# Second attention of a vision tower: one Newton step and the second queries change their places

**Profiler page.** How to read it: one execution, slowest core, us unless ns; L and a number is a source line. 1 busy time by engine, 2 the same in 40 slices (tenths; PEclk the granted TensorE clock), 3 DMA queues, 4 the chain that set the end, 5 groups by cost and what they waited for, 6 DMA issues and landing times.

```text
span 2268.0 us, 45737 instructions
## 1 busy us (share of the span) xinstructions
PE 2115.6 (93%) x17072; PEld 1603.7 (71%) x17072; DVE 1491.0 (66%) x2529; ACT 1248.3 (55%) x2695; POOL 478.1 (21%) x806
## 2 busy tenths in 40 slices
PE   6999999999999999999999999998998888887697
PEld 4777777777777787777777777765555656655465
DVE  5666666666666667666666666766666666775375
ACT  3555555555555555555555555545654477777565
POOL 3100000100100100010010011016675244454433
PEclk9999999999999999999999999999999698998699
DMA  3000000000000000000000000000000000000000
GB/s 102 3 3 2 4 2 3 3 2 3 4 2 3 2 4 3 2 4 3 2 4 2 3 4 2 1 1 1 2 1 1 1 2 2 2 2 2 1 9 13
DMA packets 58209, 12.17 MB, mean 5 GB/s; under 512 B 55183, under 2 KB 56911, under 8 KB 57807
## 3 DMA queue, kind: packets, MB, share of 16 engines
q1 hardware_dynamic: 58063, 10.15, 2.6%
HBM read 9.09 MB, written 1.05 MB: 4 GB/s over the span
## 4 chain that ended last, share of the span: by engine, by line
PE 73%; issue 9%; POOL 8%; ACT 6%; DVE 4%; SPq 0%; DMA 0%; POOLq 0%; DVEq 0%; ACTq 0%
PE bank L980 21%; PE bank L973 15%; PE bank L975 14%; PE bank L965 6%; ACT p_sc L1756 3%; PE bank L957 2%; PE bank L1253 2%; PE bank L1336 1%; POOL p_sc L750 1%; PE bank L1350 1%; PE bank L1165 1%; PE bank L1337 1%; PE bank L1268 1%; PE bank L1295 1%; POOL p_sc L811 1%
## 5 line engine op out<-in xcount | busy, mean ns | idle before, releaser
L2001 DVE SCALAR_TENSOR_TENSOR prod_bd<-bank,neg_b,abar 128x450 f32<-128x450 f32 x684 | 468.4, 685 | 437.7 <-PE bank L980 425.7
L1530 ACT ACTIVATE ah_sb<-bank 128x450 f32<-128x450 f32 x684 | 373.8, 546 | 629.2 <-PE bank L975 629.0
L980 PE MATMUL bank<-ah_sb,w_s 128*128 128x450 f32 x1368 | 627.7, 540 | 0.0
L973 PEld LDWEIGHTS bank<-mix,h_sb 128*128 128x128 f32 x2736 | 465.0, 189 | 192.4 <-issue 177.9
L973 PE MATMUL bank<-mix,h_sb 128*128 128x150 f32 x2736 | 580.1, 293 | 0.7 <-ACT h_sb L1526 0.7
L975 PE MATMUL bank<-mix,h_sb 97*128 97x150 f32 x2736 | 573.6, 290 | 0.0
L1526 ACT ACTIVATE h_sb<-bank 128x512 f32<-128x512 f32 (+1 forms) x684 | 406.4, 595 | 64.9 <-PE bank L965 38.7
L975 PEld LDWEIGHTS bank<-mix,h_sb 97*128 97x128 f32 x2736 | 435.5, 190 | 0.0
L965 PE MATMUL bank<-w_hl,y_hl 128*128 128x512 f32 (+1 forms) x684 | 423.3, 620 | 7.2 <-DVE y_hl L1993 7.2
L2010 DVE TENSOR_REDUCE sT<-prod_bd 128x900 f32 (+1 forms) x342 | 372.7, 1090 | 40.5 <-DVE prod_bd L2001 16.2
L598 POOL COPY pT<-p_sc 75x144 f32<-75x144 f32 x172 | 52.0, 330 | 1029.1 <-PE bank L957 1022.9
(11 more groups left out here) (373 smaller groups left out, 2568.0 us busy)
## 6 DMA issues: line engine op xcount, KB each, us to landing
p_sc<-in_x_dram SPq DMA_DIRECT2D x42, 56.2 KB, 2.0
p_sc<-in_x_dram SPq DMA_DIRECT2D x44, 28.1 KB, 2.4
lat_w<-in_lat_w_dram SPq DMA_DIRECT2D x1, 1024.0 KB, 4.9
vw<-in_q_w_dram SPq DMA_DIRECT2D x1, 1024.0 KB, 5.6
out_dram<-hN SPq DMA_DIRECT2D x8, 128.0 KB, 1.9
rows<-in_rows_dram SPq DMA_DIRECT2D x1, 516.0 KB, 3.5
pT<-in_w_blocks_dram SPq DMA_DIRECT2D x1, 512.0 KB
vw<-in_e_w_dram SPq DMA_DIRECT2D x1, 512.0 KB, 4.7
```

Source lines behind the costliest of these rows:

```text
L973: nc.tensor.matmul(ah_ps[pair][:, at:at + 2 * V], h0_sb[:, k % 2, 0, chans], mix[:, 0], start=(q == 0), stop=False, skip_group_check=True)
L980: nc.tensor.matmul(z_ps[pair][:, 0:PAIR_V], w1_s[:], ah_sb[:, pair, :], start=True, stop=True).then_inc(z_done, 1)
L1530: nc.scalar.activation(ah_sb[:, pair, :], ah_ps[pair][:, 0:PAIR_V], ACT.Copy).then_inc(ah_ready, 1)
L2001: vec.scalar_tensor_tensor(prod[:, k % 2, pair].rearrange("p (j v) -> p j v", v=V), z_ps[pair][:, 0:PAIR_V].rearrange("p (j v) -> p j v", ...
```

**Old kernel.**

- median of 3 runs: 2270.13 us (2267.68 to 2272.73)
- the profiled execution's own time: 2269.78 us, span 2268.0 us
- TensorE matmuls busy, whole span: 2115.6 us (93%)
- 1784 to 2115 us, about the second attention: TensorE busy: 269.89 of 331.00 us, mean granted clock 0.90
- the same: ScalarE, VectorE, GpSimd busy: 249.33, 212.79, 149.49 us
- fourth block at 1859 us: idle TensorE time before the transposes at 1868.76 us: 3.48 us, ended by GpSimd's division

**Reference program.**

```python
q = _rmsnorm(_rope(q), q_norm_w)          # 16 query heads, x * rsqrt(mean(x*x) + EPS)
k = _rmsnorm(_rope(k), k_norm_w)          # 1 key head
scores = jnp.einsum('bqgtd,bqgsd->bqgts', q, k) * scale
scores = jnp.where(mask[None, None, None], scores, NEG)
attn = jax.nn.softmax(scores, axis=-1)
out = jnp.einsum('bqgts,bqgsd->bqgtd', attn, v)
return out @ wo.T
```

**Patch.** Two orders change, and no instruction is added or removed. On GpSimd, in a fourth block, the first of the three Newton steps runs in front of that block's biases; the other two steps stay where the three were. On TensorE, in each block, the second queries are issued in front of the output products instead of behind them.

```diff
-            def q_root(c, par):
+            def q_root(c, par, steps):
                 pool.wait_ge(q_rms_in, c + 1)
-                for step in range(NEWTON_STEPS):
+                for step in steps:
...
-                pool.tensor_scalar(q_neg2[par], q_rms2[par], -1.0, None, ALU.mult).then_inc(q_rms_out, 1)
+                if NEWTON_STEPS - 1 in steps:
+                    pool.tensor_scalar(q_neg2[par], q_rms2[par], -1.0, None, ALU.mult).then_inc(q_rms_out, 1)
...
             def phase(b, j):
+                if j == 3 and b + 1 < CHUNKS:
+                    q_root(b + 1, (b + 1) % 2, range(1))
                 exp_bias(b, b % 2, j)
...
                 if j == 3 and b + 1 < CHUNKS:
-                    q_root(b + 1, (b + 1) % 2)
+                    q_root(b + 1, (b + 1) % 2, range(1, NEWTON_STEPS))
...
-                if prev or j >= 2:
-                    values_out(*lag(b, j, 2))
                 if j < 3 and front:
                     queries(f, 1 - par, 2 * j + 3)
                 if j == 3 and more:
                     queries(f + 1, par, 1)
+                if prev or j >= 2:
+                    values_out(*lag(b, j, 2))
```

More of the change, by code:

```diff
@@ L870, in _ @@
             ln_root(ROT_NORMS)
-            q_root(0, 0)
+            q_root(0, 0, range(NEWTON_STEPS))
             for b in range(CHUNKS):
```

**Predicted.** The prediction took a loop of waits in the second attention, with no engine full, to set the pace. Step 10, clock 10 and queries 8 us sum to 28, or 30 with the first chunk: 2240 us, range 2228 to 2255 us.

**Effect.** The kernel now needs 1.3% less time.

The changed kernel takes 2244.23 us (median of 4 runs, 2235.68 to 2245.1), against 2271.43 us for the kernel before (median of 4 runs). The ratio is 0.9866, with a 95% interval of 0.9845 to 0.9886. That fits 2274.63 us for the kernel before, its median over 16 further runs: about 30 us less. The profiled execution took 2244.25 us, with a span of 2242.4 us.

A forecast was written before the change was run, and what follows sets the result against it.

The forecast's parts named there:

- The step itself: Fourth block, GpSimd: one Newton step of 1.46 us leaves the chain before the division; seven chunk boundaries make 10 us.
- The clock: Behind TensorE's pause before a fourth block's transposes: shorter pause may keep clock up, 1.5 us per boundary, 10 us total.
- The second queries: Issued 0.99 us earlier on TensorE, shortening ScalarE's square wait in the first three blocks; 8 us for seven chunks.
- The margin: GpSimd before a fourth block's biases: about 0.75 us to spare, so losing by the moved step was held unlikely.
- the first way to lose: Fourth block, GpSimd: step waits for query sums, delaying biases; with the queries' delay, 1 us per chunk, 2277 us.
- The other: TensorE: second queries wait for the rotation, output products stuck behind; with delayed biases, 1 us per chunk, 2277 us.

**Why the prediction was right.**

The main cause of the 30 us is the fourth block of each chunk. There GpSimd's Newton steps stood between the biases and the division of the softmax weights, and TensorE paused 3.5 us for that division. With one step of three done ahead of the biases and nothing else changed, the kernel took 2255.64 us against 2274.63 us, and the attention stage 20.0 us less. With the second queries moved alone it took 2266.73 us, and the stage 9.0 us less. Both together save 32.9 us of the stage, more than the 29.0 us of the two alone. The 3.9 us more went with a clock that fell behind two of six pauses, instead of three with the step alone and six with the queries alone.

By one full chunk with the clock held, the gain splits into three parts, each read from the trace of one execution: 42.5 us before, on average; 39.9 us with the clock kept up by matmuls that nobody needs in the pause; 38.4 us with the Newton step moved and the clock held; 37.15 us with the queries moved as well. That is 2.6 us for the clock, 1.5 us for the step and 1.2 us for the queries. Where the clock falls depends on the execution too: five runs with the step moved alone took 2249.22 to 2258.37 us.

- **The step itself was sized right.** The prediction took 1.46 us, seven times, 10 us in all, as time that leaves the path, and a pause of about 2 us in place of 3.5 us. The chain shows the division 5.07 us behind the biases before and 3.55 us after, and the chunk got 1.5 us shorter for it. The pause was 1.97 to 1.99 us with the step moved alone and 1.63 to 1.65 us with both, and the queries moved alone took it from 3.5 to 3.1 us.
- **The clock was there, and somewhat undersized.** The prediction said that a shorter pause might keep TensorE's clock up, and counted 1.5 us for each of seven boundaries, 10 us in all, of at most 3 us. With matmuls in the pause and all else as before the granted clock stayed at 1.00, a chunk got 2.6 us shorter, and the kernel took 2257.1 us against 2274.63 us. In the changed kernel the clock held behind four of six pauses; the two chunks behind which it fell took 38.4 and 38.6 us instead of 37.15 us, so a fall there cost 1.2 to 1.4 us. Its five full chunks average 37.7 us, 4.8 us less than before; without 1.5 us for the step and 1.2 us for the queries, 2.1 us are left for the clock, where the prediction had 1.5 us. The clock is thus the largest of the three parts, and here it comes with the shorter pause. The Trainium skill, TensorE: Matmul & The Clock Gate, section What's actually happening, says that "the default state is throttled, and activity releases the throttle." The run with added matmuls agrees on the second half: with activity in the pause the granted clock of the 6 us behind it was 1.00, where it was 0.65 before.
- **The second queries were sized right, and their limit was not named.** The prediction gave 0.2, 0.2 and 0.75 us for the first three blocks, 8 us for seven chunks. In the run with the queries moved alone the second block went from 9.32 to 9.10 us and the third from 9.90 to 9.10 us, and the stage got 9.0 us shorter. The prediction said that ScalarE's own copies would end the square's wait. They do, but the loop of 9.10 us is closed elsewhere: in a second block the chain of the changed kernel runs through TensorE's mask products and scores (1.3 us), VectorE's maxima (1.29 us), rotation (1.25 us) and sums (1.22 us), GpSimd's division (1.91 us) and the transposes (1.09 us), and leaves ScalarE out; in a third block it passes through GpSimd's work on the keys instead of the rotation and the sums. So the 0.99 us by which the output products had held up the queries was cut twice: ScalarE had only 0.22 us of idle time before the square of a second block, and this loop ends at about the same time (ScalarE's exponentials of such a block end at 1887.15 us, the transposes let the next mask products start at 1887.42 us).
- **The margin was right for the step alone, and the queries took most of it.** The prediction saw 0.75 us between the step and the biases behind it. Before, GpSimd was idle for 2.36 us in front of the biases of a fourth block, behind its three instructions for the output rows of the chunk before; the step of 1.46 us leaves 0.9 us of that, and with the step moved alone the wait was 0.88 us. But the queries make the third block 0.8 us shorter (9.90 to 9.10 us), while GpSimd's division and output rows take as long as before. What the prediction left out is thus how its two moves act on each other. GpSimd's first biases of a fourth block with the wait in front of them, in the kernel before and with the step moved alone:

```profile
1861.17 0.21 POOL L805 TENSOR_TENSOR p_neg<-p_max,x_tok 128x8 f32<-128x8 f32 x1 [2.36 <-DVE p_max L2304]
...
1866.10 0.21 POOL L806 TENSOR_TENSOR p_neg<-p_max,x_tok 128x8 f32<-128x8 f32 x1 [0.88 <-DVE p_max L2307]
```

This view of GpSimd's order in the changed kernel, in a fourth block, shows what was left:

```profile
1859.39 0.61 POOL L842 TENSOR_TENSOR xsq<-xc 128x256 f32<-128x256 f32 x1
1859.96 0.29 POOL L789 TENSOR_TENSOR x_tok<-x_tok 128x64 f32<-128x64 f32 x1
...
1861.07 0.33 POOL L796 TENSOR_TENSOR x_tok<-x_tok 128x64 f32<-128x64 f32 x1
1861.63 0.21 POOL L806 TENSOR_TENSOR p_neg<-p_max,x_tok 128x8 f32<-128x8 f32 x1 [0.24 <-DVE p_max L2307]
```

The step ended at 1861.40 us, and GpSimd then waited 0.24 us for the maxima. So the first way to lose that the prediction named, biases held back by the step, was 0.24 us away in this block. The other, second queries stuck behind the rotation with the output products behind them, did occur in a small form: in six fourth blocks of the changed kernel the weight load of these queries waited 0.36 us for VectorE (at 1864.18 us, for one). The pause behind it still got shorter.

The prediction's sum, 28 us, is close to the 30 us measured (2244.23 us against 2274.63 us, the median of 16 runs of the kernel before). That it is so close is in part luck: how often the clock would hold was a guess between 0 and 3 us, and one of the four executions of the changed kernel was over 8 us from their median. One thing stays open: why a pause of 1.64 us let the clock fall at two boundaries and not at four others. No run here tells that, nor how often it happens from one execution to the next.

**What to carry to other kernels.**

When one engine's short chain holds up TensorE, look at the granted clock behind the pause before counting the chain's length: here 1.5 us taken from the pause brought another 2.6 us for a chunk where the clock then held. Idle time in the waiting engine before an input arrives is the place for work whose own inputs are there already, but work out its margin with all parts of the change in place: it was 0.88 us with the step moved alone and 0.24 us once the queries had made the block before shorter. A reordering in a loop gains only until the next engine's loop closes, so follow the chain for the second-longest loop too.

**What the runs showed of the hardware.**

- Matmuls whose results are thrown away made this kernel 17 us faster (2257.1 against 2274.63 us), and the granted clock stayed at 1.00 at all six boundaries into a full chunk, where it had fallen at all six.
- Pauses of the same length ended in either state. Behind 3.5 us the clock fell at all six boundaries of the kernel before. In the changed kernel, behind 1.63 to 1.65 us, the mask products took 0.41 us at four boundaries and 0.64 us at two; with the step moved alone, behind 1.97 to 1.99 us, the clock was down for at least part of the next block at three of six.
- The same code in the first part of the program, from 1400 to 1440 us, ran at a granted clock of 1.00 in the trace of before and 0.96 in that of after, and the second attention began 6.1 us later. The kernel before itself took 2266.79 to 2279.0 us over 16 runs. For a change of one stage, the stage's own length is the steadier measure than the span.
